# Moving front phases, projection steps and two kinds of transfers in a pipelined image kernel

### Which function is being tuned?

```python
x = x + _L0_conv_ref(_gn(x), L0_conv_gates)
x = x + _L1_conv_ref(_gn(x), ...)
# _L1_conv_ref:
x = _conv(x, w_in, 0, 1)                      # 64 -> 192 channels
xp = x in patches of 16 x 16
xp = irfft2(rfft2(xp) * fft_w)                # a filter of each channel
x = xp back as an image
x1, x3, x5 = depthwise 1x1, 3x3, 5x5 of x
g = gelu(x1)
out = _conv(concatenate([g * x3, g * x5, x1]), w_out, 0, 1)
```

### What was edited?

Second phases stand at place 7 of a half in place of 8, projection steps at 4, 6, 8 (and 1) in place of 0, 5, 8 (and 3), and the second normalization at 6 in place of 7. The first 24 slots run in pairs, the odd slot of a pair in other buffers (PSUM `mid`, SBUF `gt` and `res`, not yet in use), and normalizations of image 0 alternate with its turns. Stores of gated rows are issued by ScalarE, operand loads of the projection by SyncE, in place of the reverse. Cut to its core:

```diff
-STEP_AT = {... (0, 3, 5, 8) if H % 5 == 0 else (0, 5, 8)}
+STEP_AT = {... (1, 4, 6, 8) if H % 5 == 0 else (4, 6, 8)}
+Spare = namedtuple("Spare", "front fx f32 tmp even")
+        spare = {1: Spare(front=mid[:], fx=view(gt[0][:], 0, [[GW, 2], [512, 2], [1, 512]]),
+                          f32=view(res[0][:], 0, [[512, 2], [1, 512]]), tmp=view(res[0][:], 1024, [[512, 2], [1, 512]]),
+                          even=view(res[1][:], 0, [[1, 512]])),
+                 0: Spare(front=front[:], fx=fx[:], f32=f32[:], tmp=tmp[:], even=even[:])}
+        def early(n, F):
+            return isinstance(n, int) and n == 0 and F < 3
+        def held(n, F, s):
+            return s % 2 if early(n, F) else 0
+        def back(n, F):
+            return 2 if early(n, F) else 1
 # sync: gates_store goes, operands comes
+            def operands(n, t):
+                it, k = t // KC, t % KC
+                if t == 0:
+                    for b in range(3):
+                        sp.wait_ge(g_out[b], (n + 1) * (32 * NG // 3))
+                if t % 12 == 0:
+                    residual_in(n, t // 12)
+                sp.wait_ge(d_used[k], n * 16 + it + OPEN)
+                sp.dma_start(gt[k][:], ...Gd...).then_inc(d_in[k], 16)
+                sp.dma_start(yt[k][:], ...Y1...).then_inc(d_in[k], 16)
...
-                        if S or not (isinstance(n, int) and n == 0):
-                            gates_store(*((n, S - 1) if S else (n - 1, 2 * NG - 1)))
...
+                                if t + KC < STEPS:
+                                    operands(n - 1, t + KC)
 # scalar: the reverse
+            def gates_store(n, S):
+                act.wait_ge(glo, n * 2 * NG + S + 1)
+                act.dma_start(...Gd..., gs[S % 3][:]).then_inc(g_out[S % 3], 16)
...
                         if v == 3:
                             gates_high(n, 3 * H)
+                            if H:
+                                gates_store(n, 3 * H - 1)
+                            elif not (isinstance(n, int) and n == 0):
+                                gates_store(n - 1, 2 * NG - 1)
-                        if has_front and v in (3, 8):
+                        if has_front and v in (3, 7):
...
                         if v == 6:
                             gates_high(n, 3 * H + 1)
+                            gates_store(n, 3 * H)
...
-                        t = STEP_AT.get(((u - 2) // 9, (u - 2) % 9))
-                        if proj and t is not None and t + KC < STEPS:
-                            operands(n - 1, t + KC)
...
                     gates_high(n, 3 * H + 2)
+                    gates_store(n, 3 * H + 1)
 # vector
-                        if first is not None and v in (4, 7):
-                            norm(n + 1, first + (v == 7))
+                        if first is not None and v in (4, 6):
+                            norm(n + 1, first + (v == 6))
 # tensor, and likewise scalar and vector
-            for s in range(8):
-                turn(0, s)
-                transform(0, s)
+            for pair in range(4):
+                for s in range(2 * pair, 2 * pair + 2):
+                    turn(0, s)
+                for s in range(2 * pair, 2 * pair + 2):
+                    transform(0, s)
             for F in range(1, 3):
-                for s in range(8):
-                    expand(0, F, s)
-                    inverse(0, F, s)
+                for pair in range(4):
+                    for s in range(2 * pair, 2 * pair + 2):
+                        expand(0, F, s)
+                    for s in range(2 * pair, 2 * pair + 2):
+                        inverse(0, F, s)
```

More of the change, by code:

```diff
@@ L15 @@
+from collections import namedtuple
 from contextlib import ExitStack
@@ L50 @@
 STEPS = 16 * KC
-STEP_AT = {at: t for t, at in enumerate((H, v) for H in range(1, 16) for v in ((0, 3, 5, 8) if H % 5 == 0 else (0, 5, 8)))}
+STEP_AT = {at: t for t, at in enumerate((H, v) for H in range(1, 16) for v in ((1, 4, 6, 8) if H % 5 == 0 else (4, 6, 8)))}
 Y1G = 16 * Y1W
@@ L754, in tiles @@
                                                 [[Y1P, 16], [2 * Y1W, 8], [1, 2 * Y1W]])).then_inc(c_in[G % 3], 16)
-            def gates_store(n, S):
-                sp.wait_ge(glo, n * 2 * NG + S + 1)
-                sp.sem_inc(issued, 1)
[L759 to L762, removed]
+            def operands(n, t):
[6 more added lines that the diff above has]
+                sp.wait_ge(d_used[k], n * 16 + it + OPEN)
+                sp.sem_inc(issued, 1)
+                at = position(it)
+                sp.dma_start(gt[k][:], dram(a["Gd"], (n % RING) * GDN + (k * 16 + at) * GDP,
+                                            [[8 * GDR, 16], [GDR, 8], [1, GDR]])).then_inc(d_in[k], 16)
+                sp.dma_start(yt[k][:], dram(a["Y1"], (n % RING) * Y1N + at * Y1P + k * 8 * Y1G + 1 + TP,
+                                            [[8 * Y1W, 16], [Y1W, 8], [1, 32 * TP]])).then_inc(d_in[k], 16)
             def residual_in(n, i):
@@ L797, in body @@
                         if proj and H == 0 and sub == 2:
-                            residual_in(n - 1, 0)
+                            for t in range(KC):
+                                operands(n - 1, t)
                         for v in range(3):
@@ L821, in _ @@
             bodies(sp, body)
-            gates_store(N - 1, 2 * NG - 1)
-            residual_in(N - 1, 0)
+            for t in range(KC):
+                operands(N - 1, t)
             for t in range(STEPS - KC):
@@ L826, in _ @@
                     residual_out(N - 1, t // 12 - 1)
-                if (t + KC) % 12 == 0:
-                    residual_in(N - 1, (t + KC) // 12)
+                operands(N - 1, t + KC)
             residual_out(N - 1, 3)
@@ L877, in _ @@
             act.wait_ge(zpad, 3)
[L879 to L884, removed]
-                act.sem_inc(issued_act, 1)
[L886 to L890, removed]
+            def gates_store(n, S):
+                act.wait_ge(glo, n * 2 * NG + S + 1)
+                act.sem_inc(issued_act, 1)
+                G = S // 2
+                act.dma_start(dram(a["Gd"], (n % RING) * GDN + G // 8 * 16 * GDP + (G % 8 * 16 + S % 2) * GDR,
+                                  [[GDP, 16], [2 * GDR, 8], [1, GDR]]),
+                             gs[S % 3][:]).then_inc(g_out[S % 3], 16)
             def scale(n, qq):
@@ L907, in turned @@
                 act.wait_ge(pa, Q + 1)
-                until(act, pb, Q)
-                nc.scalar.activation(fx[:, 0], front[:], ACT.Copy).then_inc(ahi, 1)
+                until(act, pb, Q + 1 - back(n, 0))
+                b = spare[held(n, 0, s)]
+                nc.scalar.activation(b.fx[:, 0], b.front, ACT.Copy).then_inc(ahi, 1)
             def spectrum(n, s):
                 act.wait_ge(pb, slot_no(n, 0, s) + 1)
-                nc.scalar.activation(patches(0, s), front[:].rearrange("p e (x f) -> p e x f", x=4), ACT.Copy).then_inc(bhi, 1)
+                nc.scalar.activation(patches(0, s), spare[held(n, 0, s)].front.rearrange("p e (x f) -> p e x f", x=4), ACT.Copy).then_inc(bhi, 1)
             def filtered(n, F, s):
                 act.wait_ge(fm, filt_no(n, F, s) + 1)
-                until(act, pb, slot_no(n, F, s))
-                nc.scalar.activation(fx[:, 0], f32[:], ACT.Copy).then_inc(ahi, 1)
+                until(act, pb, slot_no(n, F, s) + 1 - back(n, F))
+                b = spare[held(n, F, s)]
+                nc.scalar.activation(b.fx[:, 0], b.f32, ACT.Copy).then_inc(ahi, 1)
             def evens(n, F, s):
                 act.wait_ge(pb, slot_no(n, F, s) + 1)
-                until(act, freed, slot_no(n, F, s))
-                nc.scalar.activation(even[:], front[:, 0, :], ACT.Copy).then_inc(bhi, 1)
+                until(act, freed, slot_no(n, F, s) + 1 - back(n, F))
+                b = spare[held(n, F, s)]
+                nc.scalar.activation(b.even, b.front[:, 0, :], ACT.Copy).then_inc(bhi, 1)
             def unfold_high(n, F, s):
@@ L970, in body @@
                                 norm(n + 1, first)
-                        t = STEP_AT.get(((u - 2) // 9, (u - 2) % 9))
-                        if proj and t is not None and t + KC < STEPS:
-                            operands(n - 1, t + KC)
-                        if proj and u == 8:
-                            for t in range(KC):
-                                operands(n - 1, t)
                     gates_high(n, 3 * H + 2)
+                    gates_store(n, 3 * H + 1)
                     if has_front and F:
@@ L981, in body @@
                         norm(n + 1, first + 1)
[L983 to L986, removed]
-            for s in range(8):
-                turned(0, s)
-                spectrum(0, s)
-            for F in range(1, 3):
-                for s in range(8):
-                    filtered(0, F, s)
-                    evens(0, F, s)
-                    unfold_high(0, F, s)
+            for qq in range(5):
+                if qq < 4:
```

(78 more changed lines are left out.)

12 lines of the change are left out of this document (5 added, 7 removed).

### What does the profiler show before the change?

The page is one execution under the profiler, slowest core; times in us unless marked ns, Lnnn a source line. Parts: engine busy times, 40 slices in busy tenths (PEclk is TensorE's granted clock), DMA queues, the critical chain, the costliest instruction groups (busy, mean ns, idle before and its releaser), DMA issues.

```text
span 9506.8 us, 193289 instructions
## 1 busy us (share of the span) xinstructions
PE 8186.9 (86%) x68304; PEld 4586.6 (48%) x68304; DVE 5347.7 (56%) x7025; ACT 3770.0 (40%) x5412; POOL 3690.3 (39%) x2637
## 2 busy tenths in 40 slices
PE   1999999999368898898989898898989889898996
PEld 1444444444245455555545555555555555554542
DVE  2222222222257676767767676766767676776762
ACT  0101110110245555555555555555555545555541
POOL 2112211221144454545444444544444444544441
PEclk5999999999589999999999999999999999999998
DMA  5464556543155898989888898989888898998898
GB/s 94 71 106 82 84 99 106 91 84 55 45 125 140 243 256 254 259 255 254 261 247 249 256 259 249 257 253 265 253 249 254 253 252 255 253 262 250 254 290 315
DMA packets 1295485, 1934.06 MB, mean 203 GB/s; under 512 B 113473, under 2 KB 901057, under 8 KB 1278081
## 3 DMA queue, kind: packets, MB, share of 16 engines
q1 hardware_dynamic: 1073408, 1280.71, 55.1%
q10 hardware_dynamic: 221184, 641.83, 21.1%
HBM read 1141.36 MB, written 780.93 MB: 202 GB/s over the span
## 4 chain that ended last, share of the span: by engine, by line
issue 37%; POOL 25%; PE 6%; DVE 3%; DMA 2%; ACT 1%; SPq 0%; POOLq 0%; ACTq 0%; DVEq 0%
POOL gs L852 15%; POOL y L847 7%; POOL xn L841 3%; PE dw L1184 2%; DMA yt<-Y 1%; PE front L1143 1%; DVE cw L1007 1%; PE pd L1203 1%; PE front L1153 1%; PE pd L1199 0%; PE mid L1169 0%; DVE f L1036 0%; DVE g L1058 0%; SPq L743 0%; DMA xin<-xs 0%
## 5 line engine op out<-in xcount | busy, mean ns | idle before, releaser
L1184 PE MATMUL dw<-ct,cw 128*128 128x363 f16 x18432 | 3267.9, 325 | 0.0
L852 POOL TENSOR_TENSOR gs<-g,gs 128x1104 f16<-128x1104 f32 x768 | 1853.9, 2414 | 2431.2 <-ACT gs L941 2431.2
L1184 PEld LDWEIGHTS dw<-ct,cw 128*128 128x128 f16 x18432 | 1695.3, 99 | 1368.1 <-issue 496.1
L569 PE MATMUL psC<-xn,c_Wc 128*128 (+1 forms) x9216 | 2041.7, 384 | 132.7 <-DVE img L508 89.4
L1058 DVE TENSOR_TENSOR g<-dw,g 128x363 f32<-128x363 f32 x2304 | 1198.5, 529 | 607.9 <-PE dw L1184 470.4
L847 POOL TENSOR_TENSOR y<-unfolded,y 128x512 f16<-128x512 f32 x768 | 1048.4, 1388 | 1237.8 <-ACT y L929 1237.8
L569 PEld LDWEIGHTS psC<-xn,c_Wc 128*128 128x128 f16 x9216 | 902.3, 98 | 1260.6 <-issue 132.8
L935 ACT ACTIVATE g<-mid,c_w1g 128x363 f32<-128x363 f32 x2304 | 1175.6, 557 | 805.1 <-PE mid L1169 706.3
L941 ACT ACTIVATE gs<-g 128x1104 f16<-128x1104 f32 x768 | 861.0, 1121 | 1533.9 <-DVE g L1058 1411.6
L1007 DVE TENSOR_TENSOR cw<-c_tabs,c_cmask 128x1024 f16<-128x1024 f16 x768 | 1320.0, 1719 | 0.0
L508 DVE TENSOR_TENSOR img<-psC,img 128x512 f32<-128x512 f32 x256 | 176.7, 690 | 1578.8 <-PE psC L569 1302.2
(11 more groups left out here) (98 smaller groups left out, 5573.1 us busy)
## 6 DMA issues: line engine op xcount, KB each, us to landing
Gd<-gs SPq DMA_DIRECT2D x768, 552.0 KB, 6.3
gt<-Gd ACTq DMA_DIRECT2D x768, 552.0 KB, 6.4
ct<-Y SPq DMA_DIRECT2D x384, 576.0 KB, 10.1
Y<-y SPq DMA_DIRECT2D x768, 264.0 KB, 9.0
yt<-Y ACTq DMA_DIRECT2D x768, 264.0 KB, 8.2
img<-in_x SPq DMA_DIRECT2D x32, 2048.0 KB, 24.1
raw<-in_x SPq DMA_DIRECT2D x64, 1024.0 KB, 18.0
xs<-img SPq DMA_DIRECT2D x128, 512.0 KB, 9.9
```

Source lines behind the costliest of these rows:

```text
L569: last = nc.tensor.matmul(psC[:, p, :], a["Wc"][:, wi, si * 4 + kw, :], view(xn[b][:], di * (RP + 2) * FR_W + (c * 4 + si) * FR_W + kw, [[ ...
L852: nc.gpsimd.tensor_tensor(gs[S % 3][:, 1], g[S % 2][:], gs[S % 3][:, 0], ALU.subtract).then_inc(glo, 1)
L1184: last = nc.tensor.matmul(dw[:, b, 0:NB], cw[S % 3][:, wi, q, :], view(ct[G % 3][:], s * Y1W + b * NB + (q // 2) * TP + q % 2, [[1, NB]]), ...
```

### How fast was the old version?

| what | value |
|---|---|
| median of 3 runs | 9515.73 us (9506.77 to 9524.1) |
| profiled execution, its own time | 9508.92 us |
| its span | 9506.8 us |
| TensorE busy | 8186.9 us (86%) |
| VectorE / ScalarE / GpSimd busy | 56% / 40% / 39% |
| TensorE busy, 3,250 to 5,200 us | 1751.71 of 1950 us, clock 0.96 of full |
| 16 DMA engines busy, same stretch | 0.89, 256 GB/s |
| one convolution unit in the timeline | 1.41 us |
| one projection step there (4 + 6 matmuls) | 0.64 + 0.83 us |
| from an expansion's end (5226.93 us) to its inverse (5230.98 us) | 4.05 us |

### What happened to the run time?

Run time went down by 1.5%.

The changed kernel takes 9365.94 us (median of 4 runs, 9362.28 to 9377.55) against 9515.83 us: a ratio of 0.9845, 95% interval 0.9832 to 0.9857, so about 150 us less. The profiled execution took 9367.56 us.

What follows compares the result with a forecast made beforehand. TensorE was taken to set the pace from 3,250 us on; -100 us in the steady stretch and -100 us in the first 24 slots, from 9515.83 us, gave 9,315 us, range 9,150 to 9,450 us.

Steps and rivals of the forecast that it cites:

- -100 us from the pairs: First 24 slots, run in pairs: 60 us off for overlapped copies and matmuls, 40 us for spectra not awaiting all normalizations.
- -100 us from the bodies: Steady stretch from 3,250 us: 130 us less from moved phases and steps, 30 us more before the inverse.
- 60 forecast: First 24 slots: pairs overlap one slot's copies with the other's matmuls, taking off 60 us.
- 40 forecast: First 24 slots: spectra need not wait for all normalizations, taking off 40 us more.
- the balance of two waits: Bodies: about half of the expansion's 240.1 us wait goes; the inverse gains 30 us, gap about 5 against chain 4.05 us.
- The exchange of the queues: Moving transfers between the queues changes no bytes, so it was counted as zero.
- the late operands: Fetches behind SyncE's loads and stores: 1 us more at each of 16 x 16 iterations, 256 us, about 9,570 us; slower 0.09.
- The long waits: Before the expansion, up to 4.9 us: put down to VectorE's normalization, which waits 172 us for GpSimd; they stay.

### Why was the prediction right, and where its reasons failed?

- **The main cause is the pairing of the first 24 slots.** These are the front slots of image 0, each a first phase on TensorE, copies on ScalarE and VectorE, and a second phase on TensorE, that run before the first body. With the pairs and the normalizations alternating with them, and nothing else of the change, the kernel took 9374.48 us, ratio 0.9851, against 9365.94 us and 0.9845 for the whole change. In the trace of the change the first depthwise matmul starts 127.4 us earlier (2578.6 for 2705.9 us), and the 16 bodies are only 18.4 us shorter. A slot of the expansion took 10.7 us on average; two now take 11.3 us, since one slot's copies run beside the other's matmuls and the wait before the inverse, about 3.5 us, comes once for two.
- **The total was right; the split was not, and the granted clock was missing from it.** Forecast were 9,315 us, -100 us from the pairs and -100 us from the bodies. Measured were 9,366 us, -127 and -18 us. For the pairs the waits came out as forecast: 61 us less in the expansion's slots (60 forecast) and 39 us less in the turn's, where they no longer stand behind all normalizations (40 forecast). The other 27 us are matmuls that ran faster: the granted clock was 0.82 in place of 0.59 of full between 2,450 and 2,600 us. In the bodies the forecast failed: the waits grew by 13.3 us, and TensorE's work on the same matmuls shrank by 31.7 us. At 1.2 GHz, the lower of the two clocks, it worked 18.8 us an image in place of 28.7. So the total lies in the range partly by luck: the clock, which the forecast left out, made up for some of what the bodies' waits failed to give. That the clock shortened the work is read from the traces; no run changed the clock alone.
- **The step that failed is the balance of two waits: the one before the expansion was to lose more than the one before the inverse would gain.** The forecast took half of the expansion's 240 us off, called it 130 (half is 120), and added 30 us before the inverse, since the chain of work from the expansion to the inverse took 4.05 us, read from one slot, and the gap for it would be 5 us. Over all slots of 3,250 to 9,100 us the chain (from the expansion's end to the end of VectorE's low part) was 5.07 us on average before and 5.31 us after, and TensorE is now ready for the inverse 4.46 us after the expansion, where it was after 6.06 us. So 258 of the inverses wait, 331.2 us in all, in place of 30 and 44.5 us. That took back nearly all that the expansion (240.1 to 39.4 us) and the turn (194.7 to 90.9 us) had gained, and the waits before the transform and the alignment grew by 39 and 50 us.
- **VectorE's low part, the last operation of the chain, is much of the error.** After the change it took 1.23 us when GpSimd was idle beside it and 2.93 us when GpSimd was busy for over half of it (before: 1.23 and 2.33 us), on average 1.70 us before and 1.94 us after. The Trainium skill (SBUF — State Buffer, "Who interferes with whom") says that a VectorE instruction with two SBUF inputs contends with a GpSimd instruction that reads SBUF. The trace agrees, 1.23 against 2.93 us. With that operation cut to 16 elements a partition, which leaves out most of the low part, the wait before the inverse fell from 24.0 to 8.8 us an image and the time to 9199.36 us; as this also frees VectorE, it bears the chain out without giving its share alone.
- **The exchange of the queues was counted as zero because it moves no bytes; it is not.** With the pairs and the exchange at the old places the kernel took 9441.23 us, 67 us more than with the pairs alone: SyncE asks for an image's first operands only after eight stores that it takes 14 us to issue, and the projection's first step, at place 0 of a half, waited 10.8 us an image for them, against 5.0. With nothing but the three steps of that half moved to 4, 6 and 8 it took 9322.61 us. So the late operands that the forecast named as its way to a slower time are real, though at one step of each image and not at every iteration, and the change is spared because its own first step stands at place 4.
- **The other new places cost time.** From 9322.61 us, with the exchange and the later first step, to 9365.94 us with all of the change: 43 us more for the second phases at 7, the other steps and the normalization at 6. Added up in this order: -140 us for the pairs, -52 us for queues and first step, +43 us for the rest, -149 us in all. The parts depend on the order: against the pairs alone, the places with the old queues cost 112 us, the queues with the old places 67 us, and both together save 9 us, which is within the noise.
- **The long waits, laid to the normalization and forecast to stay, stayed only in part.** Waits of over 4 us made up 277 us of the 5,850 us from 3,250 to 9,100 us before and 67 us after. VectorE's wait for GpSimd ahead of the normalization grew from 172.3 to 262.2 us, and the transform, the turn's second phase, waits 39.4 us where it had not waited.
- **Open:** which of the other new places costs the 43 us was not tried, nor why the exchange with a later first step gains 52 us over the pairs alone. Why the new places with the old queues lose as much as 112 us is only partly told: a late image load in one half (21.6 us after its start, against 16.2) and a stall of ScalarE, whose removal, by handing the first fetches to SyncE, made the kernel slower (9529.49 us in place of 9486.21).

### What carries over to other kernels?

Where a chain of two phases goes round over several engines, take the length of each part as a mean over all rounds, not from one clean round, before moving work out of one gap into the other: TensorE's idle time only changes its place when the gap that shrinks falls below that mean. A serial stretch in which no other work runs is the cheap place to overlap two rounds. And moving transfers to another queue changes when they are asked for: look at what that queue issues just ahead of the first transfer that an engine waits for. Add up waits and work apart, too: in these bodies the waits did not shrink, and the gain was work at a higher clock.

### What did the runs show that was not expected?

Issuing is not free in time: eight stores of 264 KB held SyncE's queue for 14.00 us in one image of the run with the pairs and the exchange, and the first operand load behind them was asked for some 5 us later than when ScalarE issued it. And a VectorE subtraction cut from 1024 to 16 elements a partition still took 0.89 us on average, 0.17 us where GpSimd was idle and 1.88 us where it was busy for over half of it.

In the bodies the granted clock stood at 1.2 GHz for 447 us of the 5,850 us before the change and for 283 us after, though the sum of the waits was nearly the same: the change breaks long waits into short ones (258 of 1.3 us on average before the inverse). In half 1 of a body the lower clock went with the wait of the projection's first step: 12.2 us an image at 1.2 GHz with a wait of 10.8 us (pairs and exchange), 8.0 with 4.6 (before the change), 1.7 with 2.4 (after). It is no rule for the whole body: with the cut subtraction the waits of over 4 us were 121 us, fewer than before the change (277 us), and yet the clock stood at 1.2 GHz for 443 us.
